# Normalising attention values by head and projecting them unit by unit

## What was changed

The values stay with heads on partitions. A unit's denominators are brought to queries on partitions by a small product, inverted by VectorE, and spread by TensorE over the 32 partitions of their head in PSUM; VectorE multiplies `osb` by that in place. Each unit is projected by its own product against output weights laid out by partition group (zero elsewhere), added up in PSUM over the residual, which TensorE puts there by a product with the identity. VectorE reads the sum from PSUM. The centred output weights are made by VectorE from the new layout. Fills and the placing of work between steps differ too.

```diff
 PIECES_FIRST = 3
 TURN_BANKS = 4
 UNIT_BY_DVE = 2
-TAIL_FILLS = ((0, 2, 1), (0, 1, 1), (0, 2, 0))
-NORM_FILLS = ((9, 3, 5), (10, 0), (3, 9, 2, 6), (1,))
+TAIL_FILLS = (1, 1, 1)
+NORM_FILLS = ((9, 3, 5), (10, 0), (13, 2, 6), (1,))
 RAW = 2
 QUARTERED_FROM = 0
...
-    ("middle", (("wk2", D), ("wv2", D), ("wo0", D), ("wk1", D), ("wq1", D), ("wv1", D),
-                ("wo1", D))),
+    ("middle", (("wk2", D), ("wv2", D), ("wk1", D), ("wq1", D), ("wv1", D))),
+    ("out", (("wo0", D), ("wo1", D), ("wo2", D))),
...
-        wo2T, wo2_centred = sb("wo2T", [P, P]), sb("wo2_centred", [P, P])
+        wo = sb("wo", [P, UNITS, len(A) * D])
+        wo2_sums, wo2_centred = sb("wo2_sums", [P, UNITS]), sb("wo2_centred", [P, UNITS, D])
         resT, xcT, rs_rows = sb("resT", [P, P]), sb("xcT", [P, P]), sb("rs_rows", [P, P])
-        att = sb("att", [P, 2, D])
-        attT = sb("attT", [P, SQ])
...
-        VALUES_MADE = ((0, 0, 0, 0, 1, 2, 3, 4, 5, 6, 7, 8, 9, 11, 12, 16),
-                       (0, 2, 4, 8),
-                       (0, 2, 4, 6, 8, 8, 12, 16))
+        VALUES_MADE = ((0, 0, 0, 0, 1, 2, 3, 4, 5, 6, 7, 8, 9, 11, 12, 14),
+                       (0, 2, 4, 6),
+                       (0, 2, 4, 6, 8, 8, 12, 14))
...
-        TOKENS_EARLY = ({14: (0, 1)}, {3: (0, 1)}, {6: (0,), 7: (1, 2)})
+        DENOMINATORS_EARLY = ({14: (0, 1)}, {3: (0,)}, {6: (0, 1)})
+        SPREADS_EARLY = ({15: (0, 1)}, {}, {7: (0, 1)})
...
-        TOKEN_BANK = ((0, 1, 2, 6), (0, 1, 2, 6), (2, 7, 6, 0))
+        SPREAD_BANK = ((0, 1, 6, 0), (0, 1, 6, 0), (7, 2, 6, 0))
+        OUT_BANK = 2
...
+            sp.wait_ge(wo_blank, 1)
+            for h in range(HU):
+                sp.dma_start(wo[QUAD * h:QUAD * h + DH, :, :],
+                             I["out"].rearrange("(u h d) c -> h d u c", h=HU, d=DH)[h]).then_inc(loaded["out"], 16)
...
-                act.wait_ge(a.att_ps, a.turn)
-                S.mul(attT[:, 0:a.nq], PS[:, 0, 0:a.nq], ISQ if i == 2 else 1.0).then_inc(a.att_ready, 1)
...
+            def over_denominators(i, u):
+                a = A[i]
+                dve.wait_ge(a.den_ps, a.u0 + u + 1)
+                V.reciprocal(rden[:, u, 0:a.qt * HU], PS[:, SPREAD_BANK[i][u], SQ:SQ + a.qt * HU]).then_inc(a.rd_ready, 1)
             def normalise(i, u):
                 a = A[i]
-                dve.wait_ge(a.ot_ps, a.u0 + u + 1)
-                o = PS[:, TOKEN_BANK[i][u], 0:a.nq].rearrange("p (q h c) -> p q h c", q=a.qt, h=HU)
-                rd = rden[:, u, 0:a.qt * HU].rearrange("p (q h) -> p q h", q=a.qt)
-                V.reciprocal(rd, o[:, :, :, DH]).then_inc(a.rd_ready, 1)
-                dve.wait_ge(a.rd_ready, a.u0 + u + 1)
-                dst = att[:, 0:a.qt, u * HU * DH:(u + 1) * HU * DH].rearrange("p q (h d) -> p q h d", h=HU)
-                V.tensor_tensor(dst, o[:, :, :, 0:DH], rd.unsqueeze(3).to_broadcast([P, a.qt, HU, DH]),
-                                ALU.mult).then_inc(a.norm_done, 1)
+                dve.wait_ge(a.spread_ps, a.u0 + u + 1)
+                o, spread = osb[:, u, 0:a.nq], PS[:, SPREAD_BANK[i][u], 0:a.nq]
+                if i == 2:
+                    V.scalar_tensor_tensor(o, o, ISQ, spread, ALU.mult, ALU.mult).then_inc(a.norm_done, 1)
+                else:
+                    V.tensor_tensor(o, o, spread, ALU.mult).then_inc(a.norm_done, 1)
             def operands_and_maxima(i):
@@ -836,16 +840,32 @@
                 V.tensor_copy(osb[:, u, 0:a.nq], PS[:, VALUE_BANK[u], 0:a.nq]).then_inc(a.o_ready, 1)
             def normalised(i):
+                over_denominators(i, 0)
+                over_denominators(i, 1)
                 evacuate(i, UNIT_BY_DVE)
-                for u in range(UNITS):
-                    normalise(i, u)
-            def project_out(i, res, dst):
+                normalise(i, 0)
+                normalise(i, 1)
+                over_denominators(i, 2)
+                if i != 1:
+                    normalise(i, 2)
+                over_denominators(i, 3)
+                if i == 1:
+                    normalise(i, 2)
+                normalise(i, 3)
+            def projected_out(i):
                 a = A[i]
                 dve.wait_ge(a.out_ps, a.turn)
-                V.tensor_tensor(dst[:, 0:a.qt, :], PS[:, 2, 0:a.qt * D].rearrange("p (t d) -> p t d", d=D), res[:, 0:a.qt, :],
-                                ALU.add).then_inc(a.out_done, 1)
-                dve.wait_ge(a.out_done, a.turn)
+                return PS[:, OUT_BANK, 0:a.qt * D].rearrange("p (t d) -> p t d", d=D)
+            def centred_out_weights():
+                dve.wait_ge(loaded["out"], 16 * HU)
+                weights = wo[:, :, 2 * D:3 * D]
+                link(V.tensor_reduce(wo2_sums[:], weights, AX.X, ALU.add))
+                V.scalar_tensor_tensor(wo2_centred[:], wo2_sums[:].unsqueeze(2).to_broadcast([P, UNITS, D]), -1.0 / D, weights,
+                                       ALU.mult, ALU.add).then_inc(wo2_ready, 1)
...
-            link(V.tensor_tensor(XB[:], X[:], pack["bo0"].unsqueeze(1).to_broadcast([P, 2, D]), ALU.add))
+            V.tensor_tensor(XB[:], X[:], pack["bo0"].unsqueeze(1).to_broadcast([P, 2, D]), ALU.add).then_inc(A[0].residual_ready, 1)
             normalised(0)
-            project_out(0, XB, X)
-            norm(N[1], X, XN)
+            tokens = projected_out(0)
+            variance(N[1], tokens)
+            count(V.tensor_copy(X[:, 0, :], tokens[:, 0, :]))
+            normalise_tokens(N[1], tokens, XN)
+            dve.wait_ge(norm_out, N[1].tiles_before + N[1].tiles)
...
-            link(V.tensor_tensor(XB[:, 0, :], XN[:, 0, :], pack["bo1"], ALU.add))
+            V.tensor_tensor(XB[:, 0, :], XN[:, 0, :], pack["bo1"], ALU.add).then_inc(A[1].residual_ready, 1)
             normalised(1)
-            project_out(1, XB, XB)
-            norm(N[2], XB, XN)
+            norm(N[2], projected_out(1), XN)
...
             values(2, 3)
+            centred_out_weights()
             dve.wait_ge(mask1_ready, 2)
             operands_and_maxima(2)
             normalised(2)
-            dve.wait_ge(res_ready, 1)
-            project_out(2, XB, X)
-            variance(N[5], X)
+            tokens = projected_out(2)
+            variance(N[5], tokens)
+            count(V.tensor_copy(X[:, 0, :], tokens[:, 0, :]))
             dve.wait_ge(rs_ready, N[5].i + 2)
             gates(M[1], scaled_tokens)
...
-            def to_tokens(i, u):
-                a = A[i]
+            def denominators(i, u):
+                a = A[i]
+                bank = SPREAD_BANK[i][u]
+                if bank < TURN_BANKS:
+                    pe.wait_ge(a.turn_done, slots(i, len(TURNS[i])))
                 for s in range(2 * a.groups * a.steps * UNITS):
-                    if score_place(i, s) == TOKEN_BANK[i][u]:
+                    if score_place(i, s) == bank:
                         pe.wait_ge(a.exp_done, s + 1)
+                for before in range(u):
+                    if SPREAD_BANK[i][before] == bank:
+                        pe.wait_ge(a.norm_done, a.u0 + before + 1)
                 pe.wait_ge(a.o_ready, a.u0 + u + 1)
                 for q in range(a.qt):
-                    last = nc.tensor.transpose(PS[:, TOKEN_BANK[i][u], q * P:(q + 1) * P], osb[:, u, q * P:(q + 1) * P], ident)
-                last.then_inc(a.ot_ps, 1)
+                    last = mm(PS[:, bank, SQ + q * HU:SQ + (q + 1) * HU], osb[:, u, q * P:(q + 1) * P], ident[:, DH:P:QUAD],
+                              start=True, stop=True)
+                last.then_inc(a.den_ps, 1)
+            def spread(i, u):
+                a = A[i]
+                pe.wait_ge(a.rd_ready, a.u0 + u + 1)
+                for q in range(a.qt):
+                    for h in range(HU):
+                        last = mm(PS[QUAD * h:QUAD * (h + 1), SPREAD_BANK[i][u], q * P:(q + 1) * P],
+                                                   rden[:, u, q * HU + h:q * HU + h + 1].to_broadcast([P, QUAD]), ident,
+                                  start=True, stop=True)
+                last.then_inc(a.spread_ps, 1)
+            def residual(i):
+                a = A[i]
+                pe.wait_ge(a.residual_ready, a.turn)
+                for u in range(UNITS):
+                    if SPREAD_BANK[i][u] == OUT_BANK:
+                        pe.wait_ge(a.norm_done, a.u0 + u + 1)
+                pe.wait_ge(a.turn_done, slots(i, len(TURNS[i])))
+                mm(PS[:, OUT_BANK, 0:a.qt * D], ident, XB[:, 0:a.qt, :], start=True, stop=False, skip_group_check=True)
+            def project_out(i, u):
+                a = A[i]
+                pe.wait_ge(a.norm_done, a.u0 + u + 1)
+                pe.wait_ge(loaded["out"], 16 * HU)
+                for t in range(a.qt):
+                    last = mm(PS[:, OUT_BANK, t * D:(t + 1) * D], osb[:, u, t * P:(t + 1) * P], wo[:, u, i * D:(i + 1) * D],
+                              start=False, stop=u == UNITS - 1, skip_group_check=True)
+                if u == UNITS - 1:
```

(160 more changed lines are left out.)

## The computation

```python
x = x + cross_attention_0(layernorm(x), ctx)   # q, k normed by head; keys masked
x = x + ffn_block(layernorm(x))                # self-attention, norm, top-2 of 8 experts, norm
x = x + cross_attention_1(layernorm(x), ctx)   # masked by query and key; values over sqrt(8)
x = x + moe(layernorm(x))                      # top-1 of 8 experts, gelu
# in each attention, 16 heads of 8:
p = softmax(q @ k.T)
o = concat_heads(p @ v)                        # [queries, 128]
out = o @ Wo + bo                              # added to the residual
```

## Baseline

| | |
|---|---|
| time, median of 3 runs | 139.04 us (138.91 to 139.12) |
| the profiled execution's own time | 138.77 us |
| its span, slowest core (core 6) | 137.0 us |
| spans of the cores | 129.8 to 137.0 us |
| PE busy | 123.8 us (90%) |
| DVE busy | 79.6 us (58%) |
| ACT busy | 74.8 us (55%) |
| chain that ended last | PE 68%, DVE 17%, ACT 10% |
| mean granted TensorE clock, core 6 | 0.912 |

### One profiled run, no edit

One profiled execution on the slowest core, in us unless ns is written; L12 is line 12 of the kernel. 1 busy time (PEld: TensorE's weight loads), 2 busy tenths in 40 slices (PEclk: granted clock), 3 DMA queues, 4 the chain that ended last, 5 costly groups with the idle time before them and its releaser, 6 DMA issues.

```text
span 137.0 us, 3005 instructions; the slowest of 8 cores (129.8 to 137.0 us)
## 1 busy us (share of the span) xinstructions
PE 123.8 (90%) x1145; PEld 71.6 (52%) x1145; DVE 79.6 (58%) x244; ACT 74.8 (55%) x178; POOL 31.9 (23%) x70
## 2 busy tenths in 40 slices
PE   7997899879999989897988999977899989999993
PEld 2664333222333345643535997431335537999992
DVE  1416859799994343399255847157975133687400
ACT  4466768968988513478711741150635731599600
POOL 8999599920000002270001001100000001000000
PEclk9999999999999999999999988888758888888888
DMA  3798992000000000003499992000000000000000
GB/s 95 174 170 187 276 310 74 0 0 0 7 0 0 5 0 0 0 5 138 131 190 379 298 347 100 1 2 0 0 5 0 5 0 0 0 7 0 0 0 19
DMA packets 7486, 10.02 MB, mean 73 GB/s; under 512 B 680, under 2 KB 4784, under 8 KB 7472
## 3 DMA queue, kind: packets, MB, share of 16 engines
q1 hardware_dynamic: 7056, 9.44, 24.5%
q10 hardware_dynamic: 416, 0.39, 1.0%
HBM read 9.37 MB, written 0.46 MB: 72 GB/s over the span
## 4 chain that ended last, share of the span: by engine, by line
PE 68%; DVE 17%; ACT 10%; issue 3%; DVEq 0%; POOL 0%; ACTq 0%; POOLq 0%
PE PS L1025 12%; PE PS L1187 10%; PE PS L1332 9%; PE PS L1354 7%; PE PS L1165 5%; DVE mst L794 5%; PE PS L1125 4%; DVE mst L796 4%; DVE junk L790 3%; PE PS L1347 3%; ACT prob L586 3%; PE PS L1080 2%; PE PS L1147 2%; PE PS L1116 2%; PE PS L1200 1%
## 5 line engine op out<-in xcount | busy, mean ns | idle before, releaser
L586 ACT ACTIVATE prob<-PS 128x512 f32<-128x512 f32 x56 | 30.3, 595 | 13.6 <-PE PS L1165 13.2
L1025 PE MATMUL PS<-warm 128*128 128x512 bf16 x99 | 30.1, 422 | 1.5 <-POOL warm L450 0.9
L794 DVE TENSOR_REDUCE mst<-PS 128x1 bf16<-128x512 f32 x32 | 20.0, 685 | 2.4 <-PE PS L1125 2.3
L432 POOL TENSOR_TENSOR rs<-mv,minus_half 128x1 f32<-128x1 f32 (+1 forms) x5 | 2.9, 580 | 76.4 <-DVE mv L716 76.4
L1187 PE MATMUL PS<-prob,Vop 128*9 128x128 f32 (+1 forms) x320 | 17.7, 335 | 0.6 <-ACT osb L594 0.2
L1025 PEld LDWEIGHTS PS<-warm 128*128 128x128 bf16 x99 | 10.1, 110 | 11.8 <-issue 5.3
L1165 PE MATMUL PS<-Qop,Kop 64*128 64x128 bf16 (+1 forms) x160 | 11.6, 250 | 2.4 <-DVE Qop L805 1.8
L1125 PE MATMUL PS<-Kop,Qop 64*128 64x512 bf16 (+1 forms) x64 | 11.5, 379 | 1.2 <-ACT Qop L572 0.6
L1332 PE MATMUL PS<-xT,w1s 128*128 128x128 f32 x80 | 12.1, 301 | 0.0
L630 ACT ACTIVATE hid<-PS,w1s 128x128 f32<-128x128 f32 x40 | 10.9, 361 | 1.5 <-PE PS L1332 1.3
L790 DVE CUSTOM_DVE_ANT_0 junk<-PS,mask_qk 128x512 bf16<-128x512 f32 x16 | 10.2, 687 | 2.0 <-PE PS L1125 1.9
(11 more groups left out here) (213 smaller groups left out, 178.9 us busy)
## 6 DMA issues: line engine op xcount, KB each, us to landing
w1s<-in_w SPq DMA_DIRECT2D x1, 2064.0 KB, 11.7
w2s<-in_w SPq DMA_DIRECT2D x1, 2048.0 KB, 18.2
w1s<-in_w SPq DMA_DIRECT2D x1, 1032.0 KB, 10.4
w2s<-in_w SPq DMA_DIRECT2D x1, 1024.0 KB, 12.9
Kop<-kept_k SPq DMA_DIRECT2D x12, 64.0 KB
pack_middle_rows<-in_middle_rows SPq DMA_DIRECT2D x1, 584.0 KB, 9.1
pack_middle<-in_middle SPq DMA_DIRECT2D x1, 448.0 KB, 7.9
kept_k<-kparts SPq DMA_DIRECT2D x1, 384.0 KB, 2.4
```

What stands on the lines that cost most here:

```text
L586: S.activation(prob[:, u % 2, (2 * k + s % 2) * BANK:(2 * k + s % 2 + 1) * BANK], PS[:, score_place(i, s), :], ACT.Exp, scale=a.exp_scale) ...
L794: V.tensor_reduce(mst[:, g, b, column:column + 1], PS[:, bank, :], AX.X, ALU.max).then_inc(a.turn_done, 1)
L1025: mm(PS[:, bank, :], repeated(P), repeated(BANK), start=True, stop=True)
```

## Forecast, written ahead of the run

TensorE's own order of work, in the chain from last value products to output product, was taken as the bound. Terms +2.3, +0.8, +0.8, +0.3 and -1.0 summed to +3.2 us: 142.2 us, range 138.2 to 145.2.

## On the chip

Change in run time: +4.7%.

| | before | after |
|---|---|---|
| time, median | 138.97 us (137.82 to 139.12, 4 runs) | 145.5 us (145.17 to 152.62, 4 runs) |
| ratio, 95% interval | | 1.0466 (1.0436 to 1.0497) |
| the profiled execution's own time | 138.77 us | 145.64 us |
| its span, slowest core | 137.0 us | 143.9 us |
| PE busy | 123.8 us | 131.6 us |

The kernel became slower by 6.5 us. The figures of before in the last two rows come from its runs beside the first four experiments; beside the last two, 55 cores at the full clock gave 129.7 us.

A forecast was written before the change was run, and what follows sets the result against it.

The forecast's parts named there:

- The direction, slower: Whole kernel: slower, 142.2 us, chance 0.71; faster was given 0.23 and within 0.2% 0.06.
- The prices of the products: First attention on TensorE: denominators 2.2 us for transposes of 1.3, spreads 1.8, projections and residual 2.7 for 1.2; 4.2 added.
- how much hides: First attention: about 1.9 of 4.2 us added falls into TensorE's waits and two dropped fills, leaving +2.3.
- +0.8 in the second: Second attention's tail: the same count of added TensorE work, for 128 queries, gives +0.8 us.
- +0.8 in the third: Third attention's tail: +0.8 us, because centred products of three units stand ahead of the last projection.
- The term of 1.0 us given back: Attention tails: missing residual additions and shorter chains give back 1.0 us.
- The passes over the output weights: VectorE ahead of the third attention's maxima: two passes, about 0.6 us each, mostly taken by a gap, leaving +0.3.
- the early units' products stand ahead of the last value products: Attention tails: TensorE's queue is in order, so early units' spreads and projections precede the last value products; no separate size.

The follow-up runs named there:

- the first four experiments: On the changed kernel: last values first (137.95 us), denominators by transpose (135.65), early units' projections out (141.4 at clock 0.92), early units out altogether (130.2); others full clock.
- the last two: On the changed kernel, at full clock: early units' TensorE products without VectorE's part or its hand-overs, 137.0 us; only the early units' projections kept, 131.7 us.

## Looking back

### Why the prediction was half right

The main cause of the measured outcome: TensorE was made to do more in each attention's tail than the tail had idle time for. (A tail is the end of an attention, from the last scores on; each of its four units now needs a product that brings its denominators to queries, products that spread the inverses over partitions, and a projection.) With the first three units of each attention left out of the new path, cores at the full clock took 130.2 us, against 137.0 for the changed kernel and 129.8 for the one before. With just their TensorE products back, and none of their inverses and multiplications on VectorE, they took 137.0 us again. With just their projections back they took 131.7, so projections are 1.5 us and denominators and spreads 5.3. Within the 5.3 lies a wait that is not work: in the third attention the first denominator product stands ahead of the last scores and waits for exponentials to leave its PSUM bank, and TensorE is idle for 0.70 us.

- The direction, slower, and the reason, more work on an engine that takes it in order, were right. The forecast was 142.2 us, +3.2, with a range up to 145.2. Measured were 145.5 us, +6.5; between cores of equal mean clock it was +7.2 (full clock) and +8.15 (0.92).
- The prices of the products held in the first attention. A denominator product was put at 0.28 us and took 0.25 (0.99 for four), eight spread products at 0.45 and took 0.50, a projection at 0.28 and took 0.22. The residual's product took 0.63 us, where the sum left about 0.5 for it (2.7 us less eight projections). In the third attention, at a granted clock of 0.81, the products were dearer: 0.33 us for a denominator (0.67 for two) and 0.34 for a centred product (1.01 for three). What a denominator costs is, by these rows, mostly its weight load: four columns stream through, and it takes as long as a projection with 128, while its loads stand end to end. The Trainium skill, page "TensorE: Matmul & The Clock Gate", section "LDWEIGHTS (loading the stationary operand)", has the load's time go by the columns of the stationary operand. The trace agrees: loads of 128 columns of values took 0.97 us for eight records (0.12 each), and loads of 32 columns for the spreads 0.81 us for thirty-two (0.025 each).
- The term that failed first is how much hides. The prediction let 1.9 of the first attention's 4.2 us fall into waits and dropped fills, and left +2.3 there, +0.8 in the second and +0.8 in the third. The three tails grew by 3.15, 1.60 and 1.91 us, and the third attention by 1.06 us more ahead of its last exponentials, through two denominator products and their wait for a PSUM bank (0.62 us idle there at a clock of 0.81). The sum had no term for that wait. In the first attention before, from 43.57 to 50.80 us, TensorE was busy for 6.53 of 7.23 us, fills included, as the last value products started as soon as the last exponentials ended; most of the tail was a chain of dependent steps that the new path keeps (the fourth unit's copy, denominators, inverse, multiplication, projection), and the early units' work had little idle time to go into.
- The term of 1.0 us given back, for the residual additions and shorter chains, was nothing. The way from the end of the projection to the turn of the normalised tokens took 2.82 us before and 2.83 after in the first attention, 2.19 and 2.18 in the second: a key projection and fills of TensorE's, not VectorE's addition, set it. And with the early units left out, the fourth unit took 3.29 us from the copy of its values to the end of its projection, against 3.05 before: 0.2 us longer, not shorter.
- The passes over the output weights ahead of the third attention's maxima were put at +0.3 us, though two passes of 0.6 less a gap of 1.07 us leave 0.13. The maxima began 0.16 us later (0.26 at the full clock, where the gap is shorter).
- It was said that the early units' products stand ahead of the last value products. They do, but this is not what costs: with the last value products moved to the front a core at the full clock took 137.95 us, 0.95 more, because other waits lay open. In the first attention these were waits for two inverses instead of one (about 0.2 us); in the second TensorE waited for the last exponentials with the early units' work queued behind (0.5 us), and in the third as well.
- Work off TensorE was removed (a copy of ScalarE, an addition of VectorE), and with it steps that the tail of before did wait for; the work put in their place was on the engine that had none to spare.

### What to carry to other kernels

Before moving work onto the engine that already carries the chain, count its free time in the very stretch, and count a step as given back only if nothing else ends at the same time as it; here fills and a key projection stood behind both paths. Products that only move or copy small numbers through TensorE are not cheap: here one that brings out four columns of a full tile took 0.25 us, as dear as a projection. Where a product is placed early, look at which buffer it writes: one that writes a bank still being read makes the whole queue wait (0.62 us here). To tell an engine's work from its waits, run its instructions with the waits and the other engines' part gone, see whether the time moves, and check which waits the run still has.

### What the runs showed that was not expected

- The mean clocks of cores fall on a few levels in all these runs, whatever the kernel. Of the kernel before, executions with all eight cores at the full clock took 132.2 us, and ones with some cores at 0.92 took 137.2 to 137.7; in its profiled execution cores 2 and 3 were granted 0.81 of the full clock, neither of its two levels (1.2 and 2.4 GHz), from 90 us on, while cores 0 and 1 of the same die kept 1.00. That is 5 us, nearly as much as the change, so whole-chip medians of two kernels can be compared only where the clocks are.
- Eight spread products of 32 columns each in four partition groups took 0.50 us, where eight projections would take 1.8 us (an estimate from 0.89 us for four). Yet forty-eight of them for the early units, with their denominators, cost more than the projections.
- A product of the identity with 256 columns of residual took 0.63 us on the chain, 0.21 us more than the addition on VectorE that it replaced (0.42 us), which ran beside TensorE's key projection and was not on the chain.
